# Expert routing: gating in four chunks, one list of rounds per half of the tokens, lists joined by a maximum, slot table turned on TensorE

### What does this kernel compute?

```python
TOPK = 8; NUM_EXPERTS = 64; FFN = 384; CAPACITY = 160
shared_out = _swiglu(x, shared_w1, shared_w2)
gates = jax.nn.softmax(x @ wg.T, axis=-1)
w_topk, idx_topk = jax.lax.top_k(gates, TOPK)
denom = jnp.maximum(w_topk.sum(-1, keepdims=True), jnp.finfo(jnp.float32).eps)
w_topk = w_topk / denom
...
order = jnp.argsort(flat_e)
se, st, sw = (flat_e[order], flat_t[order], flat_w[order])
...
rank = jnp.arange(A) - starts[se]
valid = rank < CAPACITY
buf = jnp.zeros((NUM_EXPERTS, CAPACITY, H), x.dtype).at[se, rank].set(x[st], mode='drop')
```

### What does the change do?

Gating is done in four chunks of four tiles, ordered so that one chunk's normalisation, logits, exponential and picks interleave with the next one's. Picks are taken from the exponentials, without dividing by their sum first; the running sum starts from a base and has the jumps between tiles in its other operand, and so gives the keys' numbers in one pass per chunk. The rounds run over half the tokens (1024 keys) instead of two quarters, are written out rather than looped, write their eight maxima straight into the list, and start each round eight keys further on, since the eight largest of what is left can't be needed from a longer stretch; the first round reads the keys from PSUM. The list of the second half is copied in reversed order and joined with the first by one maximum. Ten small matmuls with columns of the identity put the slots into the table's layout in PSUM, in place of the way over DRAM and one transpose.

```diff
+        logits = [pl[:, 0:TPC], pl[:, 2 * TPC:3 * TPC],
+                  pd[:, 0:TPC * NE].rearrange("p (t e) -> p t e", e=NE), pl[:, TPC:2 * TPC]]
+
+
+        turns = [(n, at, c % CAP, c // CAP, m) for n, at, c, m in (
+            (0, 0, 0, 128), (1, 0, 128, 32), (1, 32, 160, 32), (1, 64, 192, 64), (2, 0, 256, 64), (2, 64, 320, 64),
+            (3, 0, 384, 64), (3, 64, 448, 32), (3, 96, 480, 32), (4, 0, 512, 128))]
...
-            sp.wait_ge(final_ready, 1)
-            sp.dma_start(slots.rearrange("(e c) -> e c", c=CAP), final[:]).then_inc(slots_out, 16)
-            sp.wait_ge(slots_out, 16)
-            sp.dma_start(flat_slots[:], slots.rearrange("(n p) -> n p", p=P)).then_inc(slots_in, 16)
             sp.wait_ge(rows_out, 32)
-            sp.wait_ge(slots_in, 16)
...
-            step(pool.memset(one[:], 1.0))
-            step.then(pool.iota(basei[:], pattern=[[8 - 8 * P, NT]], base=NZ + 1, channel_multiplier=-8))
+            step.then(pool.iota(basei[:], pattern=[[-8 * P * TPC, NCH]], base=NZ + 1, channel_multiplier=-8))
             pool.tensor_copy(base[:], basei[:]).then_inc(base_ready, 1)
             norms.roots(pool, step, 0)
+            step.then(pool.memset(jump[:], 0.0))
+            for c in range(NCH):
+                j = pool.memset(jump[:, c * TPC + 1:(c + 1) * TPC, 0:1], float(8 - 8 * P))
+            j.then_inc(base_ready, 1)
...
-            act.wait_ge(centred, 1)
-            act.activation(R[:], G[:], ACT.Exp).then_inc(exp_ready, 1)
+            for c in range(NCH):
+                at = slice(c * TPC, (c + 1) * TPC)
+                act.wait_ge(centred, c + 1)
+                act.activation(R[:, at], G[:, at], ACT.Exp).then_inc(exp_ready, 1)
...
-            norms.rows(dve, step, 0, X, Hn, normed)
...
+            def measured(c):
+                norms.statistics(dve, step, 0, c, X)
+            def applied(c):
+                norms.apply(dve, 0, c, X, Hn).then_inc(normed, 1)
+            def centre(c):
+                at = slice(c * TPC, (c + 1) * TPC)
+                dve.wait_ge(logits_psum, c + 1)
+                step.then(v.tensor_reduce(small[:, 0, at], logits[c], AX.X, ALU.max))
+                v.tensor_tensor(G[:, at], logits[c], per_row(small[:, 0, at], NE), ALU.subtract).then_inc(centred, 1)
+            def pick(c):
+                tiles = range(c * TPC, (c + 1) * TPC)
+                at = slice(c * TPC, (c + 1) * TPC)
+                flat = "p t e -> p (t e)"
+                dve.wait_ge(exp_ready, c + 1)
+                for t in tiles:
+                    step(v.max(top[:, t, :], R[:, t, :]))
+                step.wait()
+                for t in tiles:
+                    step(v.match_replace(G[:, t, :], top[:, t, :], R[:, t, :], -1.0))
+                step.wait()
+                step.then(v.tensor_scalar(M[:, at], G[:, at], 0.0, None, ALU.is_lt))
+                if c == 0:
+                    dve.wait_ge(base_ready, 2)
+                step.then(v.tensor_tensor_scan(C[:, at].rearrange(flat), jump[:, at].rearrange(flat),
+                                               M[:, at].rearrange(flat), base[:, c:c + 1], ALU.add, ALU.subtract))
+                h, j = divmod(c * TPC, NT // 2)
+                v.tensor_tensor(key[:, j:j + TPC, h], C[:, at], M[:, at], ALU.mult).then_inc(key_ready, 1)
+            measured(0)
+            measured(1)
+            applied(0)
+            measured(2)
+            applied(1)
+            measured(3)
+            applied(2)
+            centre(0)
+            applied(3)
+            centre(1)
+            pick(0)
+            centre(2)
+            pick(1)
+            centre(3)
+            pick(2)
+            pick(3)
+            step(v.tensor_reduce(small[:, 1], R[:], AX.X, ALU.add))
+            step.then(v.tensor_reduce(small[:, 0], top[:], AX.X, ALU.add))
+            step.then(v.scalar_tensor_tensor(small[:, 1], small[:, 1], FEPS, small[:, 0], ALU.mult, ALU.max))
             v.reciprocal(small[:, 2], small[:, 1]).then_inc(picked, 1)
...
-            step.then(v.tensor_copy(keyT[:], pl[:].rearrange(flat)))
...
-            with dve.Fori(0, ROUNDS) as i:
...
-            step.then(join(P, early[:], joined))
-            join(NE, joined[0:NE, :], final).then_inc(final_ready, 1)
+            src = pl[:].rearrange("p t e -> p (t e)")
+            for i in range(ROUNDS):
+                found = lists[:, 8 * i:8 * i + 8]
+                step.then(v.max(found, src[:, 8 * i:]))
+                if i + 1 < ROUNDS:
+                    rest = slice(8 * i + 8, TOK // 2)
+                    step.then(v.match_replace(keyT[:, rest], found, src[:, rest], 0.0))
+                src = keyT
+            step.then(v.tensor_copy(turned_late[:], lists[NE:2 * NE, ::-1]))
+            v.tensor_tensor(final[:], lists[0:NE], turned_late[:], ALU.max).then_inc(final_ready, 1)
             dve.wait_ge(slots_psum, 1)
-            keys = pd[:, 0:NG * GC].rearrange("p (g c) -> p g c", c=GC)
+            keys = pd[:, 0:GC * NG].rearrange("p (c g) -> p g c", c=GC)
...
+            def turn(c):
                 pe.wait_ge(normed, c + 1)
                 if c >= 2:
                     pe.wait_ge(hT_ready, c - 1)
                 for j in range(TPC):
                     t = pe.transpose(pt[c % 2][:, j * P:(j + 1) * P], Hn[:, c * TPC + j, :], ident[:])
                 t.then_inc(hT_psum, 1)
-            pe.wait_ge(hT_ready, NCH)
-            for t in range(NT):
-                m = pe.matmul(pl[:, t, :], hT[:, t * P:(t + 1) * P], wg[:], start=True, stop=True)
-            m.then_inc(logits_psum, 1)
+            def score(c):
+                pe.wait_ge(hT_ready, c + 1)
+                if c == 3:
+                    pe.wait_ge(centred, 1)
+                for j in range(TPC):
+                    t = c * TPC + j
+                    m = pe.matmul(logits[c][:, j], hT[:, t * P:(t + 1) * P], wg[:], start=True, stop=True)
+                m.then_inc(logits_psum, 1)
+            def turn_keys(k):
+                pe.wait_ge(key_ready, 3 + k)
+                if k == 0:
+                    pe.wait_ge(centred, NCH)
+                flat = pl[:].rearrange("p t e -> p (t e)")
+                for j in range(k * TPC, (k + 1) * TPC):
+                    m = pe.transpose(flat[:, j * P:(j + 1) * P], key[:, j].rearrange("p h e -> p (h e)"), ident[:])
+                return m
+            turn(0)
+            turn(1)
+            score(0)
+            turn(2)
+            score(1)
+            turn(3)
+            score(2)
+            score(3)
...
-                if c == 1:
-                    pe.wait_ge(key_ready, 1)
-                    flat = pl[:].rearrange("p t e -> p (t e)")
-                    for j in range(NT // 2):
-                        m = pe.transpose(flat[:, j * P:(j + 1) * P], key[:, j].rearrange("p h e -> p (h e)"), ident[:])
-                    m.then_inc(keyT_psum, 1)
+                if c == 0:
+                    turn_keys(0)
+                    turn_keys(1).then_inc(keyT_psum, 1)
...
-            pe.wait_ge(slots_in, 16)
-            pe.transpose(pd[:, 0:NSLOT // P], flat_slots[:], ident[0:NSLOT // P, 0:NSLOT // P]).then_inc(slots_psum, 1)
+            pe.wait_ge(final_ready, 1)
+            for n, at, c, e, rows_ in turns:
+                m = pe.matmul(pd[at:at + rows_, n * NG:(n + 1) * NG], final[:, c:c + rows_], ident[0:NE, e:NE:GE],
+                              start=True, stop=True)
+            m.then_inc(slots_psum, 1)
```

More of the change, by code:

```diff
@@ L669 @@
 ROUNDS = CAP // 8
-CAP_BITS = CAP.bit_length()
-SHIFT = 2 ** (CAP_BITS - 1)
 FEPS = 1.1920928955078125e-07
@@ L678, in load_group, with route @@
     eng.dma_start(W2[:], io["w2T"][bass.ds(g, 1)].rearrange("g p e j h -> (g p) e j h")).then_inc(loaded, 16)
-def route(nc, io, X, ident, rows, slots, tab, ST, W1, W2):
+def route(nc, io, X, ident, rows, tab, ST, W1, W2):
     with ExitStack() as ctx:
@@ L703, in route @@
         small = sb("small", [P, 4, NT])
-        one = sb("one", [P, 1])
-        basei, base = sb("basei", [P, NT], I32), sb("base", [P, NT])
+        jump = sb("jump", [P, NT, NE])
+        basei, base = sb("basei", [P, NCH], I32), sb("base", [P, NCH])
         key = sb("key", [P, NT // 2, 2, NE])
         keyT = sb("keyT", [P, TOK // 2])
[L708 to L714, removed]
+        lists = sb("lists", [P, CAP])
+        turned_late, final = sb("turned_late", [NE, CAP]), sb("final", [NE, CAP])
         dest = sb("dest", [P, NG, GC])
@@ L729, in route @@
         key_ready, keyT_psum = sem("key_ready"), sem("keyT_psum")
-        final_ready, slots_out, slots_in, slots_psum = (
-            sem("final_ready"), sem("slots_out"), sem("slots_in"), sem("slots_psum"))
+        final_ready, slots_psum = sem("final_ready"), sem("slots_psum")
         weights_ready, rows_out = sem("weights_ready"), sem("rows_out")
@@ L734, in route @@
             sem("up_psum"), sem("silu_ready"), sem("gated"), sem("down_psum"), sem("down_read"))
```

(24 more changed lines are left out.)

### What did one profiled run look like?

How to read it: one execution, slowest core, us unless ns; L and a number is a source line. 1 busy time by engine, 2 the same in 40 slices (tenths; PEclk the granted TensorE clock), 3 DMA queues, 4 the chain that set the end, 5 groups by cost and what they waited for, 6 DMA issues and landing times. The chain is left out here.

```text
span 1054.0 us, 12581 instructions
## 1 busy us (share of the span) xinstructions
PE 772.8 (73%) x4153; PEld 495.1 (47%) x4153; DVE 662.7 (63%) x1340; ACT 349.5 (33%) x612; POOL 557.7 (53%) x465
## 2 busy tenths in 40 slices
PE   4568888748500799999963489498989998299994
PEld 2234444333100798988963333132323323257992
DVE  4677777468996133222322965999999995842335
ACT  2436656504200233222320025643434341022233
POOL 3965532222400667777761230599999992432333
PEclk9769999958855799999996788699999999589998
DMA  2586777060000468677735316045433500255832
GB/s 60 131 168 137 135 156 314 2 218 25 20 0 7 101 260 259 236 234 236 244 109 195 147 20 148 1 99 100 116 101 115 107 20 1 72 206 210 295 133 80
DMA packets 67329, 137.52 MB, mean 130 GB/s; under 512 B 13046, under 2 KB 38944, under 8 KB 65092
## 3 DMA queue, kind: packets, MB, share of 16 engines
q1 hardware_dynamic: 58068, 123.53, 39.0%
q0 software_dynamic: 7616, 13.21, 4.9%
q10 hardware_dynamic: 1584, 0.01, 0.1%
HBM read 111.27 MB, written 27.87 MB: 132 GB/s over the span
## 5 line engine op out<-in xcount | busy, mean ns | idle before, releaser
L1452 POOL TENSOR_TENSOR m_dbu<-m_du,m_bs 128x1024 f32<-128x1024 f32 x64 | 148.6, 2348 | 2.6 <-DVE m_h L1636 2.6
L1796 PE MATMUL m_acc<-m_hc,identity 128*128 128x512 f32 x256 | 127.9, 624 | 25.2 <-DVE m_hc L1647 25.1
L1636 DVE TENSOR_TENSOR_SCAN m_h<-m_da,m_dbu 128x1024 f32<-128x1024 f32 x64 | 144.0, 2268 | 0.4 <-ACT m_da L1526 0.4
L1069 DVE TENSOR_TENSOR e_a<-e_px,e_silu 128x480 f32<-128x480 f32 x64 | 42.1, 657 | 139.5 <-ACT e_silu L1034 139.5
L999 POOL DMA_INDIRECT e_g<-expert_rows,row_table x80 | 76.8, 960 | 81.0 <-POOLq L35 56.9
L1526 ACT ACTIVATE m_da<-m_delta,m_nega 128x510 f32<-128x510 f32 x128 | 83.0, 680 | 109.7 <-DVE m_h L1636 109.7
L451 DVE TENSOR_REDUCE a_mx<-a_s 128x2 f32<-128x512 f32 x128 | 83.7, 687 | 42.3 <-PE a_s L551 41.3
L1009 POOL DMA_INDIRECT pick_results<-e_out,row_table x80 | 79.3, 991 | 36.9 <-issue 23.8
L414 ACT ACTIVATE a_pt<-a_s 128x512 f32<-128x512 f32 x128 | 74.2, 599 | 63.7 <-PE a_s L563 62.4
L1796 PEld LDWEIGHTS m_acc<-m_hc,identity 128*128 128x128 f32 x256 | 44.2, 191 | 105.5 <-DVE m_hc L1647 57.8
L1034 ACT ACTIVATE e_silu<-e_px 128x480 f32<-128x480 f32 x64 | 36.5, 570 | 129.7 <-PE e_px L1123 129.7
(11 more groups left out here) (345 smaller groups left out, 1455.0 us busy)
## 6 DMA issues: line engine op xcount, KB each, us to landing
w<-in_w1T_dram SPq DMA_DIRECT2D x16, 1536.0 KB
s_w<-in_wts_dram SPq DMA_DIRECT2D x22, 768.0 KB, 4.7
m_bs<-state_inputs SPq DMA_DIRECT2D x16, 1024.0 KB, 8.5
w<-in_w2T_dram SPq DMA_DIRECT2D x16, 768.0 KB
pick_results<-a_zero SPq DMA_DIRECT2D x16, 512.0 KB, 7.0
c_z<-pick_results SPq DMA_DIRECT2D x16, 512.0 KB, 11.2
a_bounce<-a_part SPq DMA_DIRECT2D x8, 768.0 KB, 6.2
m_cs<-state_inputs SPq DMA_DIRECT2D x16, 256.0 KB, 3.2
```

Source lines behind the costliest of these rows:

```text
L1452: pool.tensor_tensor(dBu[m % SRING][:], du[:, :, c * CH:(c + 1) * CH], row, ALU.mult).then_inc(dBu_ready, 1)
L1636: v.tensor_tensor_scan(hst[m % SRING][:].rearrange("p h t -> p (h t)"), dA[m % 2][:].rearrange("p h b t -> p (h b t)"), dBu[m % SRING][:]. ...
L1796: x = pe.matmul(acc[h][:], ident[:], hC[m % HRING][:, h, :], start=False, stop=(n == DS - 1))
```

### How long did it take before?

| quantity | value |
|---|---|
| time, median of 3 runs (lowest to highest) | 1064.36 us (1057.02 to 1066.46) |
| the profiled execution: own time / span in the trace | 1055.71 us / 1054.0 us |
| busy over the span: PE, DVE, POOL, ACT | 73%, 63%, 53%, 33% |
| granted TensorE clock, mean | 0.879 of full speed |
| HBM traffic over the span | 132 GB/s |

### Faster or slower?

New time over old: 0.9602, so faster.

| | before | after |
|---|---|---|
| time, median | 1061.68 us (1057.02 to 1066.46, 4 runs) | 1022.05 us (1017.84 to 1042.21, 4 runs) |
| ratio, with its 95% interval | | 0.9602 (0.9538 to 0.9667) |

The kernel became 39.6 us faster by the medians; the interval of the ratio is 35 to 49 us of 1061.68. The VectorE chain of the routing stage is the same in both within 0.8 us.

What follows compares the result with a forecast made beforehand. VectorE was taken to set the routing stage's pace, its savings moving the expert stage forward whole. Rounds 11, join and slots 18 and front 10 make 39 us: 1064 - 39 = 1025 us, between 1014 and 1034.

Steps and rivals of the forecast that it cites:

- Join and slots: End of routing stage: two 64x160 passes, ten small matmuls and five table operations left, 4.5 of 22.50 us; 18 saved.
- Rounds: Routing rounds: 39 passes over 1024 shrinking to 872 keys, no copies, 46.5 us against 57.70; 11 saved.
- Front: Routing before the first round: chunks fill idle time, long operations go, about 28 us against 38.50; 10 saved.
- the forecast's rival: Expert stage: a quarter of matmuls at half clock gives back some 46 us, about 1071 us; held unlikely, slower 0.01.
- The shared expert: Work beside the routing stage: claimed to end well before the slots are ready, as before; no size given.

### Why was the prediction right?

The forecast was 1025 us, and 1022.05 us were measured. It summed three savings on VectorE's chain in the routing stage, 11 us of the rounds, 18 us of join and slots and 10 us of the front, and held that nothing else would limit the stage or give the time back. That the number came within 3 us is in part luck: the three savings as measured come to 37, two less than the forecast 39, and the kernel before, taken at 1064 us, came out at 1061.68 with a fourth execution.

**The main cause.** VectorE's chain sets the length of the routing stage, in the front together with what it waits for, and this chain became 37.1 us shorter: from the first statistics to the first gather 120.41 us before and 83.30 after. The whole time fell by 39.6 us, and the 37.1 are inside the 35 to 49 us that the measured ratio of 0.9602 (0.9538 to 0.9667) stands for. With only the second of the two joins made a reversed copy and a maximum in the old kernel, the join's stretch fell from 17.09 to 9.20 us and the first gather moved by 7.8 us: what VectorE saves there arrives.

**Join and slots: 18 us forecast, 18.3 measured.** The largest part, and nearly all of it is the join. 62 small operations, most of them waiting for the one in front and none over 0.4 us, became two: 17.09 us to 0.63. The way over DRAM, which looks costly, was worth 1.9 us: with it put back into the new kernel the list-to-table stretch was 4.16 us in place of 2.27.

An operation of the join on 160 elements took 0.32 us in the trace before, and one over 1024 elements 1.22 us, so about half of the 0.32 us was there whatever the length: (1.22 - 0.32) / 864 is 1.04 ns an element, 0.17 us for 160. The Trainium skill ("VectorE: DVE Perf Modes", the section on the TRN2 errata) gives an f32 tensor-tensor operation as elements plus 151 cycles at 0.96 GHz; by that an estimate for 160 elements is 324 ns. The trace agrees, with means of 317 and 324.

**Rounds: 11 us forecast, 10.7 measured.** The sum was built on passes, 41,000 keys against 36,900 and fixed parts, and came out at 46.5 us for 47.10 measured. Where the 10.7 us lie was then taken apart by runs. Without the copies, the old rounds took 52.65 us in place of 57.82: 5.2 us. With one list per half and no shrinking, 50.26: 2.4 us more, about 1.3 of them the replacement behind the last maximum, which the new rounds leave out. With the shrinking stretch, 47.10: 3.2 us. The forecast named the 355 ns mean of one copy but not what it meant: a copy that doesn't wait takes 0.15 us and costs a round next to nothing (2.64 us without copies, 2.65 with), and one that meets a GpSimd multiplication is held until that ends. In the old loop the waiting copies, not the number of copies, were the cost: 4.8 us of the 57.70 for which VectorE counted as busy were such waiting. An estimate made ahead of that run, that all of the copies were worth 7.4 us, was too high for that reason.

The Trainium skill ("GPSIMD Engine Reference", Specifications) says that GpSimd shares its SBUF interfaces with VectorE, with contention for VectorE instructions in a two-port mode or with two SBUF inputs. The traces agree in that copies and tensor-tensor operations are held (0.92 to 1.40 us in place of 0.15, and 1.30 in place of 0.42) while MAX8 and MATCH_REPLACE8 keep their 0.67 us beside a multiplication; which of the two cases a copy is, no run here shows.

**Front: 10 us forecast, 8.0 measured.** This is the term that was mis-sized. The forecast counted 28 us to the first round and 30.24 were measured. It had the idle part filled, and that came: VectorE's idle time in the front fell from 12.2 to 3.9 us. It also had VectorE's own work shrink, by the long operations that go, and that hardly came: busy time was 26.33 us before and 26.93 after, 1.7 of them the holding told next. The scan of 2.23 us, for one, became four of 0.75, 3.0 in all. The larger part of the miss is the holding of VectorE beside GpSimd. A timeline of the changed kernel (GpSimd's multiplication first):

```profile
245.30 2.50 POOL L775 TENSOR_TENSOR r_act_in<-r_silu,r_linear 128x512 f32<-128x512 f32 x2 [13.91 <-ACT r_linear L799]
...
246.82 1.12 DVE L832 TENSOR_SCALAR r_m<-r_g 128x256 f32<-128x256 f32 x1
...
247.98 0.75 DVE L835 TENSOR_TENSOR_SCAN r_c<-r_jump,r_base,r_m 128x256 f32<-128x256 f32 x1
248.46 1.33 POOL L775 TENSOR_TENSOR r_act_in<-r_silu,r_linear 128x512 f32<-128x512 f32 x1 [0.66 <-ACT r_linear L799]
248.76 1.30 DVE L838 TENSOR_TENSOR r_key<-r_c,r_m 128x256 f32<-128x256 f32 x1
249.99 1.21 DVE L856 TENSOR_REDUCE r_small<-r_r 128x16 f32<-128x1024 f32 x1
250.12 0.66 PE L913 MATMUL r_pl<-identity,r_key 128*128 128x128 f32 x4 [2.43 <-DVE r_key L838]
```

The comparison at 246.82 took 1.12 us where the first chunks' took 0.29, and the product at 248.76 took 1.30 where others took 0.42; they end at 247.94 and 250.06, just after the shared expert's multiplications on GpSimd end (247.80 and 249.79). That is 0.83 + 0.87 = 1.7 us of the 2.2 us missed. The sums that were moved behind the picks also stand ahead of the first round: TensorE had turned the last keys at 250.78, and the first MAX8 started at 251.80, when the sums were done. With the chunked gating alone, the front saved 7.1 us but the old loop behind it lost 2.5 us, since more of its copies ran beside the shared expert.

**What the forecast held would not happen.** TensorE's clock did not take the saving back: the forecast's rival, a quarter of the expert matmuls at half clock for 46 us, would show in the granted clock of the expert stage, which was 0.92 before and 0.91 after. The shared expert did end before the slots were ready, but by less: TensorE had been idle for 54.7 us when the slots came before, and for 13.1 us when the list came after. The expert stage took 225.84 us before and 232.96 after in the traces compared, and 227 to 238 us in those of five kernels with parts of the change, with TensorE's waits ahead of its matmuls (11.3 to 26.7 us in all these). These waits end when the next group's weights have landed: in all 25 whose landing is in a trace the matmul starts 0.09 us behind it. Kernels with 112 to 117 us of routing had the long ones as often as those with 85 us, so the shorter routing is not their cause; why the weights land later in some executions the traces don't show. That scatter is the reason why the times tell the parts of the change apart less well than the stretches of the traces do.

### What carries over to other kernels?

Where one engine is busy for a whole stage and the others idle, add up the chain of small dependent operations first: 62 operations of 0.4 us and less were worth more here than any shorter pass or a saved trip to DRAM, and an order of the data (one list reversed) replaced the second join's share of them by one copy and one maximum. Read the same instruction's duration over the whole timeline, not its mean: a mean of 355 ns that is 150 ns in quiet stretches tells of a wait for another engine, and such an instruction gains from being left out or moved, not from being made smaller. A part of a change measured alone can lose to a wait that another part takes away, so the parts need not add up as times.

### What did the runs show of the hardware that was not expected?

A VectorE copy of only 8 elements per partition was held until GpSimd's f32 multiplication beside it ended, up to 1.40 us (2.25 us with the chunked gating alone, beside a multiplication of 2.35) in place of 0.15, while MAX8 and MATCH_REPLACE8 of the same loop ran on undisturbed at 0.67 us. A MAX8 over 1024 keys took 1.23 us and one over 512 took 0.68, so the second half of a long stretch costs 1.08 ns a key, near the 1.04 ns of the other operations. The first MAX8, which reads its keys from PSUM, took 1.17 us for 1024 keys, no more than the ones that read SBUF.
